# Layer 3's first chunk rounded and scored among the value products; layer 2's router coefficients one job sooner, its two output sums ahead of the row statistics

### What does this kernel compute?

```python
# x: (4, 256, 128), ctx: (4, 256, 128)
# layer 2, feed-forward
xn = layernorm(x)
probs = softmax(xn @ Wg + bg); top1 = argmax(probs)
for e in range(8):
    coef = where(top1 == e, probs[..., e], 0)[..., None]
    h = gelu(xn @ W1[e] + b1[e])
    out += coef * (h @ W2[e] + b2[e])
x = x + tanh(g_ffn[2]) * out
# layer 3, attention: 8 heads of 64
xc, ln = layer_norm(ctx), layer_norm(layernorm(x))
q = (ln @ Wq) * 64 ** -0.5
k = concat(rope((xc @ Wkv)[..., :512]), (ln @ Wkv)[..., :512])   # 512 keys a batch
v = concat((xc @ Wkv)[..., 512:], (ln @ Wkv)[..., 512:])
x = x + tanh(g_xattn[3]) * (softmax(q @ k.T) @ v @ Wo)
```

### What was edited?

Layer 2: the router's coefficients are computed by VectorE at job 4 and not 5. After the experts, VectorE makes both additions to `x` and then the statistics of all rows; before, each addition was followed by its own half's statistics. Layer 3: ScalarE rounds chunk 0 as soon as the third piece of context keys is turned, ahead of the load of its exponential table and of the value copies, and GpSimd takes chunk 0's remainders ahead of the fourth piece. TensorE makes the scores of round 0 between `vl.3` and `vl.4`, and their minima and exponentials stand among the value copies. The 9 and the 6 unread products around round 0 are gone.

```diff
--- before.py
+++ after.py
@@ -50,7 +50,7 @@
 PIECES = {0: 6, 2: 2}
 
 PIECE_AT = {0: [0, 1, 2, 3, 4, 5], 2: [0, 2]}
-ROUTE_AT = {0: (0, 1, 2, 3, 5), 2: (0, 1, 2, 3, 5)}
+ROUTE_AT = {0: (0, 1, 2, 3, 5), 2: (0, 1, 2, 3, 4)}
 COEF_AT = {0: 8, 2: 6}
 TAKE_AT = {0: (12, 14, 14, 16), 2: (8, 9, 11, 12)}
 JOBS = {0: 8, 2: 4}
@@ -697,13 +697,22 @@
             pool.wait_ge(m["down"], E * 4)
             nc.gpsimd.memset(VX[:, :, :, DH3:DH3 + 1], 1.0).then_inc(vones, 1)
             nc.gpsimd.memset(arenaB[:, 16 * NH3 * (DH3 + 1):], 0.0).then_inc(vones, 1)
+            def rest_of_chunk(g):
+
+                for k, (hi, lo, raw) in enumerate(chunk(g)):
+                    pool.wait_ge(pair_hi, 2 * g + k + 1)
+                    nc.gpsimd.tensor_tensor(lo, raw, hi.bitcast(F32), ALU.subtract).then_inc(pair_lo, 1)
+
             rsqrt(7)
             rsqrt(8)
             for c in range(4):
 
+                if c == 3:
+                    rest_of_chunk(0)
                 pool.wait_ge(rope_in, 2 * c + 2)
                 nc.gpsimd.tensor_tensor(KT3[:, c, :, 0:S], KT3[:, c, :, 0:S], k_swapped(c), ALU.add) \
                     .then_inc(rope_done, 1)
+
             def root(b):
 
                 c = slice(2 * b, 2 * b + 2)
@@ -721,13 +730,6 @@
                                         spread[:, 1, s].rearrange("p (e r) -> p e r", e=E),
                                         bc(cw[:, t, :], 32), ALU.mult).then_inc(s3_ready, 1)
 
-            def rest_of_chunk(g):
-
-                for k, (hi, lo, raw) in enumerate(chunk(g)):
-                    pool.wait_ge(pair_hi, 2 * g + k + 1)
-                    nc.gpsimd.tensor_tensor(lo, raw, hi.bitcast(F32), ALU.subtract).then_inc(pair_lo, 1)
-
-            rest_of_chunk(0)
             for r in range(ROUNDS3 + TAIL3):
                 if r % 2 == 0 and r // 2 + 1 < ROUNDS3 // 2:
                     rest_of_chunk(r // 2 + 1)
@@ -836,7 +838,7 @@
 
                 for r in range(ROUNDS3 + TAIL3):
                     u = BASE[3] + 2 * r
-                    if r < ROUNDS3:
+                    if 1 <= r < ROUNDS3:
                         for k in range(2):
                             latent_exps(u + k)
                     if 1 <= r <= ROUNDS3:
@@ -1058,8 +1060,8 @@
                                          ACT.Copy).then_inc(misc_emptied_a, 1)
             act.wait_ge(vones, 2)
 
-            def values(kind):
-                for t in range(0, NT, 1 if kind == "vc" else 2):
+            def values(kind, first=0, last=NT):
+                for t in range(first, last, 1 if kind == "vc" else 2):
                     k = 4 * (t // 2) + 2 * (kind == "vl") + t % 2
                     bank = filled(act, f"{kind}.{t}")
                     nc.scalar.activation(VX[:, k, :, 0:DH3], bank.rearrange("p (h e) -> p h e", h=NH3),
@@ -1072,11 +1074,15 @@
                     nc.scalar.activation(KT3[:, c, 2 * n:2 * n + 2, S:2 * S], bank.rearrange("p (b t) -> p b t", b=2),
                                          ACT.Copy).then_inc(misc_emptied_a, 1)
                     take(f"q3.{c}.{n}", QT3[:, c, 512 * n:512 * n + 512], scale=-float(DH3) ** -0.5)
+            emptied(act, "q3.3.1")
+            act.wait_ge(rope_done, 3)
+            round_chunk(0)
             load_table(ACT.Exp)
-            values("vl")
+            values("vl", 0, 4)
+            for k in range(2):
+                latent_exps(BASE[3] + k)
+            values("vl", 4, NT)
             act.wait_ge(rope_done, 4)
-            emptied(act, "q3.3.1")
-            round_chunk(0)
             latent_attention()
 
 
@@ -1680,8 +1686,9 @@
             loaded(dve, "br2")
             split_rows(2)
             experts2()
-            add_halves("yT2", 6, 7, 6)
-            norm_rows(7, x, measured=True)
+            for n in range(2):
+                add_half(f"yT2.{n}", n, 6)
+            norm_rows(7, x, 6)
             dve.wait_ge(rows_normed, 8 * NT)
             norm_rows(8, xn)
             loaded(dve, "cos", "sin")
@@ -1696,14 +1703,17 @@
                         .then_inc(rope_in, 1)
             dve.wait_ge(vones, 2)
 
-            def values(kind):
-                for t in range(1, NT, 2):
+            def values(kind, first, last):
+                for t in range(first + 1, last, 2):
                     k = 4 * (t // 2) + 3
                     bank = filled(dve, f"{kind}.{t}")
                     nc.vector.tensor_copy(VX[:, k, :, 0:DH3], bank.rearrange("p (h e) -> p h e", h=NH3)) \
                         .then_inc(misc_emptied_v, 1)
 
-            values("vl")
+            values("vl", 0, 4)
+            for k in range(2):
+                latent_minimum(BASE[3] + k)
+            values("vl", 4, NT)
             dve.wait_ge(x_updated, 6 * NT)
             loaded(dve, "iota")
             latent_attention()
@@ -1951,9 +1961,7 @@
             def latent_attention():
 
                 for r in range(ROUNDS3 + TAIL3):
-                    if r == 1:
-                        keep_busy(6, OB[0])
-                    if r < ROUNDS3:
+                    if 1 <= r < ROUNDS3:
                         latent_scores(r)
                     if 1 <= r <= ROUNDS3:
                         for k in range(2):
@@ -2216,10 +2224,11 @@
                     nc.tensor.matmul(bank, wq3[:, P * c:P * c + P], xnT[:, 512 * n:512 * n + 512],
                                      start=True, stop=True).then_inc(misc_ready, 1)
             for t in range(NT):
+                if t == 4:
+                    latent_scores(0)
                 bank = room(f"vl.{t}")
                 nc.tensor.matmul(bank, xnT[:, P * t:P * t + P], wkv3[:, 512:1024], start=True, stop=True) \
                     .then_inc(misc_ready, 1)
-            keep_busy(9, SC[0])
             pe.wait_ge(rope_done, 4)
             pe.wait_ge(vones, 2)
             for n in ("q3.3.1", "vl.6", "vl.7"):
```

### What did one profiled run look like?

One profiled execution on the slowest core, in us unless ns is written; L12 is line 12 of the kernel. 1 busy time (PEld: TensorE's weight loads), 2 busy tenths in 40 slices (PEclk: granted clock), 3 DMA queues, 4 the chain that ended last, 5 costly groups with the idle time before them and its releaser, 6 DMA issues.

```text
span 718.2 us, 13598 instructions
## 1 busy us (share of the span) xinstructions
PE 654.9 (91%) x4502; PEld 521.9 (73%) x4502; DVE 532.4 (74%) x1569; ACT 417.0 (58%) x911; POOL 197.1 (27%) x227
## 2 busy tenths in 40 slices
PE   7689799999999999988979999898899899999987
PEld 5578699877777787766979888775633478676766
DVE  6368478887899998789769997558969356666553
ACT  3668578477666675543246664488545476666641
POOL 3123322432344551110100000227725332222211
PEclk9599999999999999999979999999999999999999
DMA  4899999675422000000150002025150000000000
GB/s 146 256 282 295 264 296 296 193 200 172 156 74 72 27 0 30 0 2 0 38 169 1 2 1 82 16 74 173 65 117 0 1 2 2 1 10 1 8 3 15
DMA packets 45854, 63.57 MB, mean 89 GB/s; under 512 B 6322, under 2 KB 26874, under 8 KB 44922
## 3 DMA queue, kind: packets, MB, share of 16 engines
q1 hardware_dynamic: 45786, 62.72, 28.8%
HBM read 44.28 MB, written 16.32 MB: 84 GB/s over the span
## 4 chain that ended last, share of the span: by engine, by line
PE 55%; DVE 20%; DMA 8%; issue 8%; ACT 6%; POOL 2%; SPq 1%; DVEq 0%; POOLq 0%; ACTq 0%
PE ps L1828 8%; PE ps L1809 6%; PE ps L1987 6%; PE ps L1989 5%; PE ps L1988 5%; PE ps L1861 4%; DMA arenaB<-relpos 3%; PE ps L1724 3%; PE ps L1875 3%; DVE PT L1206 2%; DVE hl L1497 2%; PE ps L1794 2%; DVE Sx L1194 2%; DMA relpos<-arenaB 1%; DVE PR L1489 1%
## 5 line engine op out<-in xcount | busy, mean ns | idle before, releaser
L769 ACT ACTIVATE PR<-Sx,smin 128x256 f32<-128x256 f32 (+1 forms) x264 | 102.4, 447 | 73.9 <-DVE smin L1194 72.0
L1828 PE MATMUL ps<-v,PT 128*128 128x96 f32 x768 | 103.7, 280 | 11.5 <-DVE PT L1206 11.5
L1828 PEld LDWEIGHTS ps<-v,PT 128*128 128x128 f32 x768 | 96.2, 197 | 16.0 <-DVE PT L1206 15.8
L651 POOL TENSOR_TENSOR wl<-ring,wh 128x256 fp32r<-128x256 f32 x64 | 56.8, 893 | 182.4 <-ACT wh L900 182.4
L1809 PE MATMUL ps<-in_front,PR 128*128 128x128 f32 x656 | 97.8, 280 | 1.4 <-ACT PT L803 0.8
L1809 PEld LDWEIGHTS ps<-in_front,PR 128*128 128x128 f32 x656 | 75.1, 144 | 14.5 <-issue 11.3
L1268 DVE TENSOR_REDUCE smin<-ps 128x1 f32<-128x512 f32 x64 | 41.2, 685 | 43.0 <-PE ps L1861 42.9
L796 ACT ACTIVATE PR<-ps,smin 128x512 f32<-128x512 f32 x64 | 43.4, 683 | 48.2 <-DVE smin L1268 40.6
L1206 DVE COPY PT<-ps 128x512 f32<-128x512 f32 x100 | 68.6, 686 | 2.2 <-PE ps L1809 1.9
L1987 PE MATMUL ps<-xh,wh 128*128 128x512 f32 x160 | 64.1, 401 | 4.2 <-ACT PT L954 3.4
L1724 PE MATMUL ps<-ones 128*128 128x128 f32 x504 | 65.3, 285 | 1.0 <-POOL ones L597 1.0
(11 more groups left out here) (319 smaller groups left out, 1341.4 us busy)
## 6 DMA issues: line engine op xcount, KB each, us to landing
arenaB<-relpos SPq DMA_DIRECT2D x48, 256.0 KB, 4.3
relpos<-arenaB SPq DMA_DIRECT2D x32, 256.0 KB, 4.3
arenaA<-cwd SPq DMA_DIRECT2D x16, 512.0 KB, 5.5
ring<-in_f_dram SPq DMA_DIRECT2D x24, 256.0 KB, 4.0
relpos<-sg SPq DMA_DIRECT2D x16, 256.0 KB, 5.1
arenaA<-qpd SPq DMA_DIRECT2D x6, 576.0 KB
arenaA<-kpd SPq DMA_DIRECT2D x18, 192.0 KB
ring<-in_g_dram SPq DMA_DIRECT2D x16, 128.0 KB, 3.5
```

The lines of the kernel that those rows point to most:

```text
L651: nc.gpsimd.tensor_tensor(wl[:, s, a:a + PIECE], ring[:, s, a:a + PIECE], wh[:, s, a:a + PIECE].bitcast(F32), ALU.subtract).then_inc(m["w_ ...
L769: ins = nc.scalar.activation(PR[:, u % 2, k * w:(k + 1) * w], Sx[:, u % 2, k * w:(k + 1) * w], ACT.Exp, bias=smin[:, u % 2, k:k + 1], scal ...
L1828: ins = nc.tensor.matmul(OB[grp % 2][:, 9 * hh:9 * hh + WIDE], pt, v9[:, a:a + WIDE], start=(jt == 0), stop=(jt == last))
```

### What were the times without the change?

| | before |
|---|---|
| time, median of 3 (lowest to highest) | 723.72 us (718.91 to 723.95) |
| profiled execution, its own time | 720.15 us |
| its span | 718.2 us |
| mean granted TensorE clock | 0.974 |
| TensorE (PE) busy | 654.9 us, 91% |
| VectorE (DVE) busy | 532.4 us, 74% |
| ScalarE (ACT) busy | 417.0 us, 58% |
| GpSimd (POOL) busy | 197.1 us, 27% |

### Faster or slower?

The kernel now needs 0.54% less time.

| | before | after |
|---|---|---|
| median of 20 runs each, side by side | 722.34 us (716.24 to 725.93) | 717.51 us (715.1 to 721.66) |
| ratio, after to before | | 0.9946, 95% interval 0.9927 to 0.9965 |
| profiled execution, its own time; span | 720.15 us; 718.2 us | 716.98 us; 715.0 us |

What follows compares the result with a forecast made beforehand. TensorE was taken to set the pace nearly everywhere; 1.1 + 1.3 + 1.0 = 3.4 us gave 720.2 us from the median, stated as 719.9 us for scatter and a lower profiled run, range 716.0 to 723.7 us.

Steps and rivals of the forecast that it cites:

- Coefficients one job sooner: Layer 2, job 6: TensorE's 1.28 us wait for VectorE's coefficients goes if they are made one job earlier; 1.1 us won.
- The fear: Near layer 2's end, where VectorE is busy 14.57 us of 15, some of the 1.1 us could be lost.
- Sums ahead of the statistics: End of layer 2: the second addition comes 1.3 us sooner, moving the key and value products by 1.3 us.
- Round 0 among the value products: Layer 3 attention: the value products begin round 1 about 1.0 us sooner; the wait at vl.2 grows to about 2.
- The strongest way to slower: Layer 3, vl.2: the longer wait lowers the clock, losing over 4 us, ending at 724.5 us; no chance of its own given.

### Why was the prediction right, and which term was mis-sized?

The change made the kernel 3.9 us faster (ratio 0.9946, interval 0.9927 to 0.9965); the prediction summed three terms to 3.4 us and gave 719.9 us with a range of 716.0 to 723.7, and the median is 717.51 us. (The recorded 723.72 us less 3.4 is 720.3, not 720.2; nothing hangs on it.) The main cause of the gain is that TensorE, which paces this kernel, lost two waits and a stretch of products that nobody reads, and that nothing behind took the time back: 1.0 to 2.1 us at layer 2's router coefficients, 1.3 us at layer 2's two sums, and 1.7 us at the start of layer 3's attention. Together that is 4.0 to 5.1 us, inside the interval of the timed gain (2.5 to 5.3). From the third round of that attention (round 2) to the end the kernel took 145.86 us before and 145.80 after.

- **Coefficients one job sooner, predicted 1.1 us.** Right. TensorE's 1.28 us wait at their turning is gone. From the last product ahead of the turning to the turning of the sums, all at the full clock, kernels with the old coefficients took 49.08 to 49.84 us and those with the early ones 47.76 to 48.05 us. The fear that VectorE, nearly always busy at the end of the layer, would take it back did not come true.
- **Sums ahead of the statistics, predicted 1.3 us.** Right. With this change alone the stretch from the turning of the sums to round 2's scores in layer 3 fell from 51.82 to 50.50 us, 1.32 us. The statistics had the slack that was claimed: VectorE still waited 4.62 us ahead of its first work on the turned rows, after 5.64 before.
- **Round 0 among the value products, predicted 1.0 us.** The term was mis-sized: with the layer 3 part alone the same stretch is 50.16 us, so 1.66 us. The cost was foreseen (the wait at the third value product grew from 0.87 to 1.84 us, "about 2" in the prediction). Round 1 begins 1.29 us sooner, for 1.0 predicted, and another 0.37 us comes at round 2, where the prediction named the wait for GpSimd but gave its end no price.
- **What the 15 unread products are worth.** The prediction let them "go" without a price, and their price hangs on what else is changed. Left in, they undo the gain: on top of the early sums (50.50 us), rounding the first chunk early makes the stretch 51.14 us, moving round 0's scores as well makes it 51.08, and only leaving out the unread products makes it 48.82. They are 3.51 us of TensorE in a row there, of which 2.26 us were on the path. In the kernel before, the 9 ahead of round 0 delayed nothing: without them it began 45.88 us behind the turning of the sums, and 45.89 with them.
- **Why they could not be left out alone.** With the unread products taken out of the kernel before, and nothing else, it became 0.41% slower (interval 0.21 to 0.61%): TensorE waited 2.37 us for GpSimd ahead of round 0 and 1.82 us for the exponentials ahead of round 1, its granted clock was 0.51 for 14 us from the end of the first wait on, and round 3 came 4.35 us later. In the changed kernel the longest waits there are 1.84, 0.83, 1.09 and 0.79 us, with products between them, and the clock is 1.00.
- **The strongest way to slower** was that the longer wait at the third value product, with the unread products gone, would let the clock fall and cost over 4 us. It did not in the changed kernel, but where only the products are removed the clock does fall, for a loss of 3.0 us; the rival was a real mechanism, with its trigger in another gap, ahead of round 0.

The clock fall that every trace here has, in layer 2 in or just behind the wait of 2.48 us for the gelu table, slowed TensorE's products for 3 to 4 us in some executions and 5 to 6 us in others (0.50 is 1.2 GHz, 1.00 is 2.4 GHz). The Trainium skill says on its page "TensorE: Matmul & The Clock Gate", section "What's actually happening", that the number of products which run at the lower clock when a kernel starts varies between runs of the same kernel. These traces agree for a fall in the middle of one: the kernel before and the one with the layer 3 part alone have the same code up to there, and about 6 products of the first and 14 of the second ran at the lower clock. This is one reason why the single parts, worth 1 to 2 us, could not be told from zero by times alone. It is not the whole scatter: the first product behind the gelu table load already stands anywhere between 463.36 and 472.22 us in these traces.

What stays open: every distance is from one profiled execution of its kernel, and the kernels with the old coefficients differ among themselves by 0.8 us in the stretch that gives the coefficients' worth. And scores late, with the first chunk's rounding and remainders early and no unread products, was not run. So it is not shown whether the clock holds in the changed kernel because round 0's scores stand among the value products or because GpSimd's remainders, for which TensorE waited 2.37 us, come early; both were changed together.

### What carries over to other kernels?

Products that nobody reads and that keep the clock up are free only while they fill a wait; when work is moved so that the waits they filled go away, take both steps together, as here where moving the scores with these products left in gained 0.06 us, removing the products alone lost 0.4%, and both together gained 1.7 us. An operation that frees a buffer for the bounding engine goes ahead of one that only feeds a later stage (two additions ahead of the statistics: 1.3 us). For changes of 1 to 2 us in 720, measure between two events of one trace that enclose the change, in a stretch that has the same granted clock in both kernels.

### What did the runs show of the hardware?

- A wait of TensorE of 2.37 us was followed by 14 us at a granted clock of 0.51, with a second wait of 1.82 us in them; waits of 1.84, 0.83, 1.09 and 0.79 us with four to fourteen instructions between them left it at 1.00.
- 15 products of 128x128 in fp32 appear as 30 instructions and took 3.51 us, 0.23 us for each product; counting instructions as products, or products as instructions, mis-sizes them by two.
- The load of the exponential table took 1.28 us on ScalarE, and the next operation there began 0.02 us behind its end (555.68 + 1.28 = 556.96, next start 556.98). The Trainium skill, page "ScalarE: Activation LUTs", section "What ACT_TABLE_LOAD costs", gives 1283 ns for the load, with which the trace agrees, and a drain of about 1380 ns beside it, of which nothing is seen here: the rounding ended at 555.67 us and the load began at 555.68.
